# Neighbour tables in units of four columns, and gather attentions in pairs of units and single ones

**Profile.** One profiled execution on the slowest core, in us unless ns is written; L12 is line 12 of the kernel. 1 busy time (PEld: TensorE's weight loads), 2 busy tenths in 40 slices (PEclk: granted clock), 3 DMA queues, 4 the chain that ended last, 5 costly groups with the idle time before them and its releaser, 6 DMA issues. The chain is left out here.

```text
span 5700.4 us, 66374 instructions
## 1 busy us (share of the span) xinstructions
PE 2927.4 (51%) x15435; PEld 2126.1 (37%) x15474; DVE 3152.6 (55%) x7513; ACT 1626.1 (29%) x2975; POOL 2099.7 (37%) x2048
## 2 busy tenths in 40 slices
PE   0440065896995952566552399867201222343347
PEld 0330064785885852344341144456100111222124
DVE  8886386775776561222225644542555666576563
ACT  0322042773771211222221254322101222222222
POOL 1036212001001526555651000035465666566561
PEclk9999999998996975677776699989655566666678
DMA  0311054543433220011014544422322222232220
GB/s 29 68 33 31 8 192 152 183 138 120 134 96 105 67 92 10 20 26 28 19 27 147 202 160 154 163 82 85 118 72 74 73 71 74 74 81 74 61 56 19
DMA packets 330419, 487.29 MB, mean 85 GB/s; under 512 B 160791, under 2 KB 248223, under 8 KB 328226
## 3 DMA queue, kind: packets, MB, share of 16 engines
q1 hardware_dynamic: 198098, 270.00, 15.0%
q0 software_dynamic: 88656, 176.16, 11.3%
q10 hardware_dynamic: 43520, 39.65, 2.2%
HBM read 370.78 MB, written 137.27 MB: 89 GB/s over the span
## 5 line engine op out<-in xcount | busy, mean ns | idle before, releaser
L2303 POOL DMA_INDIRECT l3a_got<-rows,l3a_idx x896 | 944.6, 1054 | 540.0 <-issue 274.9
L2398 PE MATMUL ps<-l3a_xt,l3a_w 128*128 128x512 f32 (+1 forms) x448 | 271.8, 771 | 741.2 <-issue 413.1
L1629 PE MATMUL ps<-l0a_all_rows,l0a_w 128*128 128x257 f32 x2500 | 556.6, 382 | 28.2 <-DVE l0a_w L1749 28.2
L2701 POOL DMA_INDIRECT l1a_got<-rows,l1a_idx x448 | 446.7, 997 | 322.7 <-DVEq L2886 178.9
L1629 PEld LDWEIGHTS ps<-l0a_all_rows,l0a_w 128*128 128x128 f32 x2500 | 475.8, 191 | 101.7 <-issue 31.9
L2724 PE MATMUL ps<-xt,l1w_w 128*128 x640 | 275.9, 562 | 350.6 <-issue 173.9
L2022 PE MATMUL ps<-l2a_table,l2a_count 128*128 128x512 bf16 x1837 | 411.8, 384 | 60.7 <-DVEq L2117 58.7
L2398 PEld LDWEIGHTS ps<-l3a_xt,l3a_w 128*128 128x128 f32 x448 | 113.8, 280 | 879.1 <-issue 878.8
L2327 ACT ACT_TABLE_LOAD x99 | 127.0, 1283 | 953.9 <-DVEq L2469 632.4
L2724 PEld LDWEIGHTS ps<-xt,l1w_w 128*128 128x128 f32 x640 | 154.3, 247 | 468.8 <-issue 439.6
L2022 PEld LDWEIGHTS ps<-l2a_table,l2a_count 128*128 128x128 bf16 x1875 | 185.1, 99 | 287.7 <-issue 72.7
(11 more groups left out here) (985 smaller groups left out, 6700.7 us busy)
## 6 DMA issues: line engine op xcount, KB each, us to landing
l0a_held<-counts SPq DMA_DIRECT2D x130, 640.0 KB, 3.9
counts<-count_held SPq DMA_DIRECT2D x13, 3200.0 KB, 9.8
l2a_held<-counts SPq DMA_DIRECT2D x65, 640.0 KB, 3.8
l3a_got<-rows,l3a_idx POOLq DMA_INDIRECT x896
l_y<-l1a_y_sb ACTq DMA_DIRECT2D x20, 640.0 KB
l2a_table<-rows SPq DMA_DIRECT2D x16, 640.0 KB
l2a_state<-l2a_seen SPq DMA_DIRECT2D x1, 9984.0 KB
l2a_seen<-l2a_state POOLq DMA_DIRECT2D x12, 768.0 KB, 5.8
```

The source lines that it names most:

```text
L1629: ins = pe.matmul(sums_of(n, k, D + 1), w[:, at, k * P:(k + 1) * P], all_rows[:, at, 1:RW], start=(at == 0), stop=False)
L2303: pool.indirect_dma_start(out=got[:, at:at + RW], out_offset=None, in_=rows[:, :], in_offset=bass.IndirectOffsetOnAxis(ap=idx[:, a, k:k + ...
L2398: ins = pe.matmul(ps[:, m, 0:size * P], w1[:, x, k, m * P:(m + 1) * P], xt[:, 0:size, k, :], start=(k == 0), stop=(k == KT - 1))
L2701: pool.indirect_dma_start(out=got[:, at:at + RW], out_offset=None, in_=rows[:, :], in_offset=bass.IndirectOffsetOnAxis(ap=idx[:, a, k:k + ...
```

**Timings so far.**

| | us |
|---|---|
| median time | 5694.27 |
| the profiled execution | 5701.82, span 5700.4 |
| PE busy | 2927.4 (51%) |
| DVE busy | 3152.6 (55%) |
| ACT busy | 1626.1 (29%) |
| POOL busy | 2099.7 (37%) |
| half of the multiplication of a layer 3 step (L2478) | 224 of 1.215 |
| first level of its sum (L2486) | 112 of 1.258 |
| stretch 2215 to 2990, layer 1 gate attention beside experts | PE 439.56, DVE 176.07, POOL 448.73 busy |
| stretch 4200 to 5650, layer 3 attention beside experts | PE 469.18, DVE 894.05, POOL 874.77 busy |

**Computes.**

```python
# gate of layer 1: 4 heads of 4 values, and the node itself as one more edge
e = leaky_relu(a_src[src] + a_dst[dst])
ee = exp(e - segment_max(e, dst)[dst])
alpha = ee / (segment_sum(ee, dst)[dst] + 1e-16)
agg = segment_sum(h[src] * alpha[:, :, None], dst)
# layer 3: the same over the main graph, 8 heads of 32 values
```

**Patch.** Both tables have units of four columns (`UNIT`); a tile of the main table has at least 5 of them and one of the gate table at least 3. The attentions take two units in a step, and one or two single units of a tile by themselves (last in layer 3, first in the gate attention); one step always is a pair. The number of the first step, of pair and single steps, and the place where they part are computed once for each tile (`steps_of`). The tables are filled and written in two halves of the tiles, by SyncE and ScalarE alone, and the gate table is filled ahead of the weight rows (`side.place`). In layer 2 the largest and smallest scores are gathered in `prepare` (`extremes`), the clearing of `seen` comes later, and the loop over the rows computes the next part's differences in two pieces.

```diff
+UNIT = 4
-            n_units = eng.value_load(s.trips_i[0:1, bass.ds(t, 1)], min_val=1, max_val=SLOTS)
+            n_units = eng.value_load(s.trips_i[0:1, bass.ds(t, 1)], min_val=1, max_val=s.whole_row)
...
             with eng.Fori(0, n_units) as u:
-                eng.dma_start(s.table[bass.ds((to + u) * (P * SLOTS), P * SLOTS), 0].rearrange("(p s) -> p s", s=SLOTS),
-                              s.ell[:, bass.ds(t, 1), bass.ds(u * SLOTS, SLOTS)].rearrange("p o s -> p (o s)")).then_inc(stored, 16)
+                eng.dma_start(s.table[bass.ds((to + u) * (P * s.slots), P * s.slots), 0].rearrange("(p s) -> p s", s=s.slots),
+                              s.ell[:, bass.ds(t, 1), bass.ds(u * s.slots, s.slots)].rearrange("p o s -> p (o s)")).then_inc(stored, 16)
...
-                table_part(m, 2, 1)
+                odd_tiles(m)
...
-                table_part(g, 3, 1)
+                odd_tiles(g)
...
+                def steps_of(s, alone_first):
...
+                    ch(dve.scalar_tensor_tensor(alone[:, :], pairs[:, :], 2.0, units, ALU.mult, ALU.subtract))
+                    ch.add(dve.tensor_scalar(alone[:, :], alone[:, :], 2.0, None, ALU.add))
+                    ch.add(dve.tensor_scalar(pairs[:, :], pairs[:, :], 1.0, None, ALU.add))
...
-                fill(m, 2)
+                fill(m)
                 sizes_of(g, 0)
+                steps_of(m, False)
+                steps_of(g, True)
+                fill(g)
                 side.place(dve, g.ch)
-                fill(g, 3)
...
+                        if extremes is not None:
+                            for e, op in enumerate((ALU.max, ALU.min)):
+                                if t == 0:
+                                    ch.add(dve.tensor_copy(extremes[:, e, :], row_of(t, D)))
+                                else:
+                                    ch.add(dve.tensor_tensor(extremes[:, e, :], extremes[:, e, :], row_of(t, D), op))
...
-                for q in range(Q):
-                    dve.wait_ge(rows_in[q], rows_of(q))
-                    for at in range(q * QH, (q + 1) * QH):
-                        for e, op in enumerate((ALU.max, ALU.min)):
...
-                with sp.Fori(0, (total + (RING - 1)) // RING) as q:
+                with sp.Fori(0, (total + (2 * RING - 1)) // (2 * RING)) as q:
...
-                def edges(t, b, opening):
+                def edges(t, b, unit, lo, opening):
                     ch.restart()
...
+                    parts = [(unit + h, lo + h * UNIT) for h in range((SLOTS - lo) // UNIT)]
+                    here, through, last = slice(lo, SLOTS), slice(lo, SLOTS + 1), len(parts)
...
+                    for u, at in parts:
+                        ch.add(dve.tensor_tensor(e[:, at:at + UNIT, :], unit_of(u)[:, :, D:RW], er, ALU.add))
+                    ch.join()
+                    for u, at in parts:
+                        ch.add(dve.tensor_scalar(unit_of(u)[:, :, D:RW], er, 0.0, FLOOR, ALU.mult, ALU.add))
...
+                    if last == 2:
...
+                        ch.add(dve.tensor_tensor(rows[:, 0:UNIT, :, :], rows[:, 0:UNIT, :, :], rows[:, UNIT:SLOTS, :, :], ALU.add))
...
-                    edges(t, b0, True)
+                    edges(t, b0, u0, 0, True)
                     at(0)
-                    with dve.Fori(b0 + 1, b1) as b:
-                        edges(t, b, False)
+                    with dve.Fori(1, pairs) as i:
+                        edges(t, b0 + i, u0 + i * 2, 0, False)
+                    with dve.Fori(0, alone) as i:
+                        edges(t, b0 + pairs + i, u1 + i, UNIT, False)
...
-    def blocks_of(edges):
+    def blocks_of(edges, layout):
...
+    in_main, in_gate = (UNIT, 5), (UNIT, 3)
```

More of the change, by code:

```diff
@@ L119, with __init__ @@
 class Graph:
-    def __init__(self, nc, c, tag, dst, src, edges, F, hist, highs, table, base_row, entries):
+    def __init__(self, nc, c, tag, dst, src, edges, F, hist, highs, table, base_row, entries, layout, steps=None):
         self.tag, self.dst, self.src, self.edges, self.F, self.hist = tag, dst, src, edges, F, hist
@@ L133, in __init__ @@
         self.last_entry = entries.shape[0] - 1
-        self.blocks = table.shape[0] // (P * SLOTS)
-        self.trash = self.blocks - c.NT - SLOTS
+        (self.slots, self.least), self.steps = layout, steps
+        self.whole_row = WIDE // self.slots
+        self.blocks = table.shape[0] // (P * self.slots)
+        self.trash = self.blocks - c.NT - self.whole_row
         self.chunks = -(-edges // WIDE)
@@ L164, in allot @@
         self.ranked_too, self.told, self.ranked_in, self.mine_in = (sem(n) for n in ("ranked_too", "told", "ranked_in", "mine_in"))
-        self.asked, self.got, self.filled, self.emptied = (sem(n) for n in ("asked", "got", "filled", "emptied"))
+        self.asked, self.filled, self.emptied = (sem(n) for n in ("asked", "filled", "emptied"))
+        self.got = [sem(f"got_{h}") for h in range(2)]
+        self.halves = ((0, (NT + 1) // 2), ((NT + 1) // 2, NT))
         self.stored, self.stored_too, self.sized, self.padded = (sem(n) for n in ("stored", "stored_too", "sized", "padded"))
@@ L252, in signs_of, with odd_tiles @@
                     act.sem_inc(s.ranked_too, 1)
-                def table_part(s, ways, way):
+                def odd_tiles(s):
                     act.wait_ge(s.sized, 1)
@@ L257, in table_part @@
                     with act.Fori(0, n) as k:
-                        when(act, c, s.filled, k + 1)
-                        with act.Fori(0, (NT + ways - 1 - way) // ways) as h:
-                            write_tile(act, s, h * ways + way, s.stored)
+                        for half, (lo, hi) in enumerate(s.halves):
+                            when(act, c, s.filled, k * 2 + (half + 1))
+                            with act.Fori(lo // 2, hi // 2) as h:
+                                write_tile(act, s, h * 2 + 1, s.stored)
                 signs_of(m, 0)
                 signs_of(g, SPLIT)
-                table_part(m, 2, 1)
+                odd_tiles(m)
                 act.wait_ge(g.told, 1)
@@ L804, in fetch @@
                         when(pool, c, s.asked, k + 1)
[L805 to L813, removed]
+                        for half, (lo, hi) in enumerate(s.halves):
+                            for t in range(lo, hi):
+                                pool.indirect_dma_start(
+                                    out=s.raw[:, t, :], out_offset=None, in_=s.entries[:, :],
+                                    in_offset=bass.IndirectOffsetOnAxis(ap=s.at_i[:, t:t + 1].bitcast(U32), axis=0),
+                                    bounds_check=final_entry, oob_is_err=False).then_inc(s.got[half], 16)
                 def features(lo, hi):
@@ L822, in _ @@
                 order(m)
-                fetch(m, 2)
+                fetch(m)
                 pool.wait_ge(cleared_x, 1)
@@ L840, in prepare @@
 def prepare(nc, c, name, src, weights, width, norm=True, bias=None, attend=None, transposed=False,
-            hidden=None, rows=None, own=None, xn_rows=False, scores=None, neighbours=None, keep_xt=False, add=False, ready=None, lead=False, place=None, kept_rows=None, keep_xn=False, row_bias=None, rectify=False, plus=None, xn_to=None, ahead=None):
+            hidden=None, rows=None, own=None, xn_rows=False, scores=None, neighbours=None, keep_xt=False, add=False, ready=None, lead=False, place=None, kept_rows=None, keep_xn=False, row_bias=None, rectify=False, plus=None, xn_to=None, ahead=None, extremes=None):
     NB = c.NT // U
@@ L1148, in count_neighbours @@
     assert PIECES * PIECE == HI
-    UNITS = WIDE // SLOTS
-    blocks = table.shape[0] // (P * SLOTS)
+    UNITS = WIDE // UNIT
+    blocks = table.shape[0] // (P * UNIT)
     most = PAIRS * (blocks // UNITS)
@@ L1821, in _, with attend_features @@
                 ch.restart()
-def attend_features(nc, c, name, counts, base_row, rows, own, neighbours, out):
+def attend_features(nc, c, name, counts, base_row, rows, own, neighbours, ends, out):
     HI, G, Q = c.NT, 2, 5
@@ L1951, in parts @@
                         act.activation(table[:, 0, span, :], whole_rows[:, :, :], ACT.Copy).then_inc(high_part, 1)
+                        when(act, c, rest, b * Q + (q + 1))
+                        act.activation(table[:, 1, span, :], whole_rows[:, :, :], ACT.Copy).then_inc(mid_part, 1)
                         if q + 1 < Q:
@@ L2170, in _, with attend_heads_beside_experts @@
                 ch.restart()
-def attend_heads_beside_experts(nc, c, name, table, base_row, rows, H, bias, tiny, router, w_in, b_in, w_out, b_out, out):
+def attend_heads_beside_experts(nc, c, name, table, base_row, step_rows, rows, H, bias, tiny, router, w_in, b_in, w_out, b_out, out):
     DH = D // H
@@ L2187, in attend_heads_beside_experts @@
     FIRST = [sum(SIZES[:g]) for g in range(len(SIZES))]
-    blocks = table.shape[0] // (P * SLOTS)
+    blocks = table.shape[0] // (P * UNIT)
+    NT = c.NT
```

(35 more changed lines are left out.)

308 lines of the change are left out of this document (171 added, 137 removed).

**Forecast.** No single engine was taken to bound the kernel; four stretches were costed separately: 45 - 55 - 20 + 15 = -15 us. Predicted 5680 us, 8 times in 10 between 5610 and 5745.

**After the run.** Run time stayed within half a per cent, up by 0.47%.

The changed kernel takes 5725.51 us (median of 8 runs, 5713.86 to 5732.43), the kernel before on the same chips 5699.52 us (5692.22 to 5704.26). The ratio is 1.0047, with a 95% interval of 1.0036 to 1.0058: some 26 us slower. It was forecast 15 us faster.

The account below looks back on a forecast made before the run.

Parts of the forecast that it names:

- the last stretch: Layer 3 attention beside experts: VectorE's steps take 925 us against 884, fewer gathers pay part back; +15 us.
- The counts: Last stretch: 88 pair steps and 39 single ones against 112 steps; gathers from 896 to about 864.
- The pair step: Last stretch: one VectorE step on a pair of units takes 8.2 us, against 7.9 us for a step before.
- The gathers: Last stretch: gathers fall from 896 to about 864, 42 us of GpSimd's time, paying back part of the steps.
- Building: Graph building: more table writes make SyncE end last, some 190 us main and 65 us gate; +45 us.
- The gate attention: Experts beside gate attention: 64 fewer GpSimd gathers, 83 us, part lost to VectorE's waits for TensorE; -55 us.
- Layer 2: Maximum and minimum leave the feature attention's head, 48 operations of 421 ns, with the reordered loop; -20 us.
- The other side: Strongest slower case: building 80 us longer, VectorE's steps full 41 us, gate gaining only 40; near 5755 us; slower 0.35.

**Why the prediction was wrong.**

It forecast 5680 us, 15 us faster, with a chance of 0.51 for faster. The kernel became 26 us slower: 5725.5 us, 1.0047 of before.

**The main cause.** The main graph's table in units of four columns costs more than all the rest of the change gains. With the main graph alone put back to units of eight the kernel took 5600.9 us, 0.9844 of before; with it, 5725.5 us, 1.0047. That difference is about 115 us. In the single profiles of the two kernels, whose spans are 134 us apart, 49 us lie in the building of the tables and 79 in the layer 3 attention.

**The step that failed: the last stretch.** The forecast took VectorE for the engine that sets this stretch, which held. It said that the extra steps cost VectorE 41 us (88 steps on a pair of units at 8.2 us and 39 on a single unit at 5.2, against 112 at 7.9), that fewer gathers pay part of it back, and put down +15 us. The trace showed +68, and over four kernels with the new attention and four with the old one, which otherwise differ only in the gate graph or in a few added clears, the means are 81 us apart (1692 and 1611).

- *The counts were right*: 87 pair and 38 single steps, 88 and 39 forecast; 864 gathers as forecast.
- *The pair step was mis-sized*: 8.2 us forecast, 9.42 measured. The forecast added up operations. It did not see that the sum of the halves now ends the step and is waited for: 0.34 us ahead of the sum and 0.91 us behind it VectorE is idle, where before the next step began without idle time behind a multiplication of 2.35 us. Freed of the wait at its end the step took 8.42 us, the stretch 32 us less, and the kernel came out level with before (0.9994).
- *The start of a tile was left out*: five register loads in place of two lengthen VectorE's pause from 1.5 to 3.3 us. Three further loads lengthened it by 1.85 us and the stretch by 48 us, which is 25 times as much. The change's own three were worth less than that, since before the change something else held VectorE up at ten of the 25 tiles: all pauses together grew by 25 us, from 92 to 117 (28 on the means of the four kernels of each kind).
- *The gathers paid nothing back that can be seen*: 32 fewer, 42 us, but the part of GpSimd's idle time that VectorE's multiplication ended grew from 257 to 389 us. In this stretch fewer gathers only meant a longer wait.

32 us for the end of the step and 25 to 28 us for the loads are some 60 of the 81, as an estimate: the two were not undone together, and 80 small operations with no use, put ahead of the stretch, also moved the changed kernel by 30 us. The rest is not divided. The 13 steps more, which were forecast at 41 us, were not undone by themselves. And on the other side the expert choice, 26 small operations on VectorE in each of seven groups, lost stalls in every kernel that has the new attention: the seven groups together took 111 to 117 us in the four kernels with units of eight there, and 57 to 63 us in the six with units of four. The forecast had no such term. By these sums, as an estimate, the last stretch would have come out some 55 us worse still without it.

The Trainium skill ("Runtime: NRT & Kernel Launch", section "Instruction fetch mechanics") gives about 200 ns a register for the load that it calls TENSOR_LOAD and that in its table of the preamble reads from HBM. The loads here read SBUF inside the kernel's loop over tiles, and one took 0.62 us on VectorE, so that figure would have priced them too low.

**Building: right in kind, too small.** +45 forecast, +64 measured. The end did move to SyncE's table writes, away from GpSimd's gathers of `place`: before, 43 us lay between SyncE's last write and the first read of the table, and now 4. The main writes were overrated (190 us forecast, 166 measured) and the gate's underrated (65 forecast, 100 measured). The 65 does not follow from the forecast's own figures: half of 92 writes at 1.6 to 2 us each is 74 to 92 us. Both sums also took the mean of a write for the price of one more. By the runs one more write of SyncE costs 1.0 us (52 more main writes 51 us, 20 more gate writes 20 us), and the rest of its time does not go with their number.

Moving the weight rows behind the table hid nothing. Before the change VectorE placed them while it had to wait for SyncE's main writes anyway; now it stands idle there for 127 us, and the rows end at 765.8 us, 3 us before SyncE's last write. With the main table alone back in units of eight, everything behind it came earlier and building gave back 49 us. With the gate table alone put back SyncE was through 20 us earlier, but the weight rows ended at 762.8 and building gave back only 7 us. Why 29 gate writes took 80 us there, 2.8 us each, where 20 took 32 us before the change, is not shown; the weight rows now run beside them, and GpSimd no longer writes a third of the tiles.

**The gate attention: right, and better than forecast.** -55 forecast, -87 measured. The 64 gathers less (83 us) were expected to be partly lost to VectorE's waits for TensorE. They were not: VectorE ended 174 us of GpSimd's idle time after and 179 before. With the gate graph alone put back the stretch took 805 us again, against 717, and the whole kernel 5813.9 us, 1.0213 of before. Why the same idea paid in one attention and not in the other was not tested by itself, but the traces fit which engine has time to spare: in layer 1 VectorE was busy for 183 of 803 us, in layer 3 for 965 of 1626.

**Layer 2.** -20 forecast, -19 measured. No run undid this part alone. The matmuls of the layer, before and after:

```profile
L2022 PE MATMUL ps<-l2a_table,l2a_count x1837: 379/379/634, 3223.6 to 3668.7; 128*128 128x512 bf16 x184
```

```profile
L2055 PE MATMUL ps<-l2a_table,l2a_count x1837: 377/379/634, 3187.4 to 3621.8; 128*128 128x512 bf16 x184
```

From the last gate gather to the first of them it took 220.5 us before and 209.4 after, from the first to the last 445.1 and 434.4. So about half of the gain lies ahead of the loop over the rows, where the 48 comparisons had been, and half in the loop. The 48 comparisons of 421 ns alone make the 20 us that were forecast, so the loop was put at nothing and the comparisons at too much; that the sum fits is in part luck.

**The other side.** The strongest way to a slower kernel was given as 5755 us: building +80, VectorE's steps +41, the gate only -40. The time did end on that side, but by a last stretch of +68 and a gate of -87. That the result stayed within 50 us of the forecast is in part luck: the last stretch came out 53 us and building 19 us worse than forecast, the gate attention 32 us better.

**What stays open.** When the kernel before was given the same waited-for sum at the end of its steps, its step grew to 9.0 us as expected, and it became 0.8% faster. In its trace the groups of the expert choice took 47 us in place of 117, and the pauses ahead of the tiles 55 in place of 92. With 32 or 80 small operations put ahead of the stretch, which moves all later instructions of VectorE, the stalls stayed, so it is not the distance alone. What causes the stalls of 1.2 us was not found; they come and go with the code around them. For the same reason "a wait at the end of the step costs" holds for the changed kernel, where it was undone, and not for the kernel before. Nor is it known why the changed kernel became 0.5% slower with 80 such operations than with 32.

**What to carry to other kernels.**

Finer units save transfers and cost steps, register loads and writes. Count all four, and expect a gain only where the engine that takes the transfers has time to spare: here units of four were worth 94 us for the gate graph and cost 115 us for the main graph, and only half of the change should have been made. A step's time is not the sum of its operations: ask what runs behind the last long one, and whether something that is waited for now stands after it. When work is moved behind a wait, look at what filled that wait before, and at what will end last once it is moved. Price one more transfer by the difference of two runs, not by the mean of all.

**What the runs showed of the hardware that was not expected.**

- A register load on VectorE took 0.62 us (three of them 1.85 us at each of 25 tiles), and the last stretch grew by all of it, 48 us.
- Small dependent operations of 0.19 us ran one every 0.22 us or one every 1.4 us, with the same operations in the same order: seven groups of 26 took 117 us in the kernel before and 47 us in one that differs from it by one moved sum. The cause is not known.
- 80 clears of one column on VectorE, which hold up the first gather by some 10 us, left the median of the kernel before at 1.0001 and brought the changed kernel to 1.0100 of before, where 32 clears gave 1.0047. A difference of 0.5% between two kernels with such loops can be something else than what was meant to be changed.
- Where the same table went out in more and smaller writes, each further write cost SyncE 1.0 us: 111 writes of 2 KB took 166 us where 59 of 4 KB took 115, and 49 of 2 KB took 100 us where 29 of 4 KB took 80. The mean over all writes of a table was 1.5 to 2.8 us.
